# A decoder layer with a routed feed-forward part: the last layer normalisation as scale and shift on ScalarE

### What does this kernel compute?

```python
def _layernorm(x, axis=-1, eps=1e-05):
    m = jnp.mean(x, axis=axis, keepdims=True)
    v = jnp.var(x, axis=axis, keepdims=True)
    return (x - m) / jnp.sqrt(v + eps)
...
    x = _layernorm(x + _L0_attn_ref(x, ...), axis=-1)
    x = _layernorm(x + _L0_xattn_ref(x, ctx_1024, ctx_1024, mask_Bx1x1xS2_ik0, ...), axis=-1)
    x = _layernorm(x + _L0_ffn_ref(x, L0_ffn_router_w, L0_ffn_up_proj, L0_ffn_down_proj), axis=-1)
    return x
```

### What does the change do?

The six normalisations of the sorted batches and the two of the dense ones leave VectorE, where each was one operation (x - mean) * inverse root, with two scalars per token. They become one ScalarE activation, Identity with a scale (the inverse root) and a bias (the shift) per token. The shift, minus mean times inverse root, is a third small operation on POOL behind the two of the inverse root, so that the counts of these semaphores go from 2 to 3 for each batch. The text of the steps is unchanged: the steps S.finish and C.store, which VectorE had, are now ScalarE's, at the same places. The normalisations after the two attention parts stay on VectorE.

```diff
--- before.py
+++ after.py
@@ -263,7 +263,7 @@
         ys = sb("ys", [ROWS, 2, D])
         yg = wex[0:T, 2, 0:4 * D].rearrange("p (n m d) -> p n m d", n=2, m=2)
         accs = wex[0:T, 1, 0:2 * D].rearrange("p (n d) -> p n d", n=2)
-        sts, mvs, rss = sb("sts", [T, 6]), sb("mvs", [128, 2]), sb("rss", [128, 2])
+        sts, mvs, rss = sb("sts", [T, 6]), sb("mvs", [128, 2]), sb("rss", [128, 3])
         yos = wex[0:T, 0, 0:2 * D].rearrange("p (n d) -> p n d", n=2)
         grouped = nc.dram_tensor("grouped", [(E + 1) * REGION, D], F32).ap()
         g01 = sb("g01", [T, 2, E])
@@ -278,7 +278,7 @@
         acc = sb("acc", [T, 2, D])
         stc = sb("stc", [T, 6])
         mvc = sb("mvc", [128, 2])
-        rsc = sb("rsc", [128, 2])
+        rsc = sb("rsc", [128, 3])
         yo = sb("yo", [T, 2, D])
 
 
@@ -349,12 +349,12 @@
         hst_mm, hsh_ready, hsl_ready = count("hst_mm"), count("hsh_ready"), count("hsl_ready")
         sdn_mm, ys_ready = count("sdn_mm"), count("ys_ready")
         accs_ready, sts_ready, mvs_ready = count("accs_ready", 2), count("sts_ready"), count("mvs_ready")
-        rss_ready, yos_ready = count("rss_ready", 2), count("yos_ready")
+        rss_ready, yos_ready = count("rss_ready", 3), count("yos_ready")
 
         hd_high, hd_low = count("hd_high", E), count("hd_low", E)
         up_mm, th_ready, w1_ready, hd_ready = (count(n, E) for n in ("up_mm", "th_ready", "w1_ready", "hd_ready"))
         dn_mm, acc_ready = count("dn_mm", E), count("acc_ready", E)
-        stc_ready, mvc_ready, rsc_ready = count("stc_ready"), count("mvc_ready"), count("rsc_ready", 2)
+        stc_ready, mvc_ready, rsc_ready = count("stc_ready"), count("mvc_ready"), count("rsc_ready", 3)
         y_ready = count("y_ready")
 
         shift_row = sem("shift_row")
@@ -948,8 +948,19 @@
                     act.wait_ge(block_out[p], 16 * (j // 2))
                 nc.scalar.copy(ys[:, p], pd[:, 0:D]).then_inc(ys_ready.sem, 1)
 
+            def s_finish(b, p):
+                act.wait_ge(rss_ready.sem, rss_ready.at(b))
+                act.wait_ge(ys_out.sem[p], ys_out.back(b, p))
+                nc.scalar.activation(yos[:, p], accs[:, p], ACT.Identity, bias=rss[0:T, 2:3],
+                                     scale=rss[0:T, 1:2]).then_inc(yos_ready.sem, 1)
+
             def c_store(b, p):
                 at = SORTED + b
+                act.wait_ge(rsc_ready.sem, rsc_ready.at(b))
+                if b >= 2:
+                    act.wait_ge(y_out.sem[at % 2], 16 * (b // 2))
+                nc.scalar.activation(yo[:, at % 2], acc[:, (E - 1) % 2], ACT.Identity, bias=rsc[0:T, 2:3],
+                                     scale=rsc[0:T, 1:2]).then_inc(y_ready.sem, 1)
                 act.wait_ge(y_ready.sem, y_ready.at(b))
                 act.dma_start(out[bass.ds(at, 1)].rearrange("o t d -> (o t) d"), yo[:, at % 2]).then_inc(y_out.sem[at % 2], 16)
 
@@ -978,6 +989,7 @@
                 ("A", "pack"): a_pack, ("B", "shift"): b_shift, ("B", "gather"): b_gather, ("T", "turn"): b_turn, ("T", "turn_x"): b_turn_x,
                 ("C", "route2"): c_route2, ("C", "store"): c_store, ("C", "earlier"): c_earlier, ("C", "router"): c_router,
                 ("S", "turn_x"): s_turn_x, ("S", "up"): s_up, ("S", "turn"): s_turn, ("S", "down"): s_down,
+                ("S", "finish"): s_finish,
             } | {("W", str(e)): w_split(e) for e in range(E)}
               | {("B", f"unit{u}"): b_unit(u) for u in range(QUADS * NC)}
               | {("C", f"up_b{e}"): tanh(e) for e in range(E)} | {("C", f"split{e}"): high(e) for e in range(E)})
@@ -1231,10 +1243,6 @@
                 dve.wait_ge(yos_ready.sem, yos_ready.back(b))
                 statistics(b, accs[:, p], sts, mvs, sts_ready, mvs_ready)
 
-            def s_finish(b, p):
-                dve.wait_ge(ys_out.sem[p], ys_out.back(b, p))
-                normalized(b, accs[:, p], mvs, rss, rss_ready, yos[:, p], yos_ready)
-
             def gated(e):
 
                 def step(b, p):
@@ -1275,12 +1283,6 @@
                 dve.wait_ge(acc_ready.sem, acc_ready.at(b))
                 statistics(b, acc[:, (E - 1) % 2], stc, mvc, stc_ready, mvc_ready)
 
-            def c_store(b, p):
-                at = SORTED + b
-                if b >= 2:
-                    dve.wait_ge(y_out.sem[at % 2], 16 * (b // 2))
-                normalized(b, acc[:, (E - 1) % 2], mvc, rsc, rsc_ready, yo[:, at % 2], y_ready)
-
             def w_split(e):
 
                 def step(b, p):
@@ -1305,9 +1307,9 @@
                 ("B", "shift"): b_shift, ("T", "normalize"): b_normalize, ("T", "output"): b_output, ("T", "apply"): b_apply,
                 ("T", "turn_x"): b_turn_x, ("T", "logits"): b_logits,
                 ("C", "route1"): c_route1, ("C", "route2"): c_route2, ("C", "route3"): c_route3, ("C", "route4"): c_route4,
-                ("C", "route5"): c_route5, ("C", "route6"): c_route6, ("C", "route7"): c_route7, ("C", "finish"): c_finish, ("C", "store"): c_store,
+                ("C", "route5"): c_route5, ("C", "route6"): c_route6, ("C", "route7"): c_route7, ("C", "finish"): c_finish,
                 ("C", "place"): c_place, ("C", "router"): c_router, ("C", "table"): c_table, ("S", "turn_x"): s_turn_x, ("S", "up"): s_up, ("S", "turn"): s_turn,
-                ("S", "combine"): s_combine, ("S", "finish"): s_finish,
+                ("S", "combine"): s_combine,
             } | {("W", str(e)): w_split(e) for e in range(E)}
               | {("B", f"max{h}"): b_max(h) for h in range(H)}
               | {("C", f"hidden{e}"): hidden(e) for e in range(E)} | {("C", f"gated{e}"): gated(e) for e in range(E - 1)})
@@ -1321,6 +1323,11 @@
                 nc.gpsimd.tensor_scalar(rs[:, 0:1], mean_var[:, 1:2], LN_EPS, 1.0, ALU.add, ALU.mult).then_inc(rsr.sem, 1)
                 pool.wait_ge(rsr.sem, rsr.at(b, 1))
                 nc.gpsimd.tensor_tensor(rs[:, 1:2], rs[:, 0:1], pick[:, 2 + E:3 + E], ALU.pow).then_inc(rsr.sem, 1)
+
+            def root_and_shift(b, mv, mean_var, rs, rsr):
+                inverse_root(b, mv, mean_var, rs, rsr)
+                pool.wait_ge(rsr.sem, rsr.at(b, 2))
+                nc.gpsimd.tensor_scalar(rs[:, 2:3], mean_var[:, 0:1], rs[:, 1:2], -1.0, ALU.mult, ALU.mult).then_inc(rsr.sem, 1)
 
             def a_k_features(b, p):
                 for i in range(2):
@@ -1377,7 +1384,7 @@
                 return step
 
             def c_finish(b, p):
-                inverse_root(b, mvc_ready, mvc, rsc, rsc_ready)
+                root_and_shift(b, mvc_ready, mvc, rsc, rsc_ready)
 
             def c_scatter(b, p):
                 pool.wait_ge(x2_ready.sem, x2_ready.at(b))
@@ -1398,7 +1405,7 @@
                                                  ).then_inc(gathered.sem[p], 16)
 
             def s_combine(b, p):
-                inverse_root(b, mvs_ready, mvs, rss, rss_ready)
+                root_and_shift(b, mvs_ready, mvs, rss, rss_ready)
```

### What does the profiler show before the change?

The page is one execution under the profiler, slowest core; times in us unless marked ns, Lnnn a source line. Parts: engine busy times, 40 slices in busy tenths (PEclk is TensorE's granted clock), DMA queues, the critical chain, the costliest instruction groups (busy, mean ns, idle before and its releaser), DMA issues.

```text
span 323.5 us, 8333 instructions
## 1 busy us (share of the span) xinstructions
PE 278.2 (86%) x2942; PEld 204.7 (63%) x2942; DVE 215.9 (67%) x581; ACT 179.0 (55%) x388; POOL 117.3 (36%) x168
## 2 busy tenths in 40 slices
PE   4663988999989989989989998689998998988782
PEld 4342756757667767767767765455666666887671
DVE  3503681483796796796796797826788464599985
ACT  1431627657875975876876864655444765431330
POOL 8431151213244153153253686500010000288762
PEclk9895598999999999999999999779999999999998
DMA  7539410069298087099282133121132211123111
GB/s 225 221 69 343 155 25 3 3 161 294 47 282 211 11 288 201 8 284 279 45 238 45 58 112 88 45 80 46 57 97 84 81 64 54 34 59 88 55 48 43
DMA packets 27737, 37.45 MB, mean 116 GB/s; under 512 B 3441, under 2 KB 23345, under 8 KB 27697
## 3 DMA queue, kind: packets, MB, share of 16 engines
q1 hardware_dynamic: 26290, 33.95, 35.4%
q0 software_dynamic: 1152, 2.75, 2.9%
q10 hardware_dynamic: 256, 0.23, 0.3%
HBM read 20.54 MB, written 11.73 MB: 100 GB/s over the span
## 4 chain that ended last, share of the span: by engine, by line
PE 46%; issue 20%; DVE 19%; POOL 9%; ACT 3%; DMA 1%; POOLq 0%; SPq 0%; DVEq 0%; ACTq 0%
DVE mx L1056 6%; PE pa L491 5%; PE ppv L613 4%; PE pu L590 4%; PE ps L626 4%; PE pu L721 3%; PE pa L563 2%; PE pa L540 2%; POOL grouped L1388 2%; PE pa L511 2%; DVE wex_l L1288 2%; PE pa L529 2%; PE pu L768 2%; PE pu L599 2%; PE pd L788 2%
## 5 line engine op out<-in xcount | busy, mean ns | idle before, releaser
L1056 DVE TENSOR_REDUCE mx<-pu 112x1 f32<-112x375 f32 x112 | 56.4, 540 | 8.1 <-PE pu L590 7.9
L884 ACT ACTIVATE pr<-ps 125x448 f32<-125x448 f32 x96 | 47.5, 544 | 10.4 <-PE ps L626 8.0
L590 PE MATMUL pu<-kp,qp 128*112 128x375 f16 x112 | 34.2, 356 | 6.5 <-DVE mx L1056 4.6
L626 PE MATMUL ps<-qp,kp 128*125 128x224 f16 x192 | 32.0, 279 | 2.2 <-ACT pr L884 1.8
L1328 POOL TENSOR_SCALAR kf<-kf 128x512 f32<-128x512 f32 x16 | 16.3, 1020 | 35.3 <-ACT kf L835 34.7
L626 PEld LDWEIGHTS ps<-qp,kp 128*125 128x125 f16 x192 | 20.6, 141 | 11.2 <-ACT pr L884 5.9
L590 PEld LDWEIGHTS pu<-kp,qp 128*112 128x112 f16 x112 | 14.1, 133 | 21.2 <-DVE mx L1056 14.8
L613 PE MATMUL ppv<-pr,vx 125*17 125x112 f32 x768 | 26.9, 272 | 0.0
L1376 POOL TENSOR_TENSOR hd_l<-hd,hd_h 128x224 f16<-128x224 f32 x16 | 10.3, 655 | 42.8 <-ACT hd_h L927 42.6
L1348 POOL TENSOR_TENSOR kc_l<-kc,kc_h 128x750 f16<-128x750 f32 x8 | 12.5, 1558 | 34.9 <-ACT kc_h L828 34.8
L491 PE MATMUL pa<-x_both_in,wqk 128*128 128x112 f32 x128 | 19.0, 312 | 4.4 <-DMA wqk<-in_w_q 4.4
(11 more groups left out here) (218 smaller groups left out, 701.9 us busy)
## 6 DMA issues: line engine op xcount, KB each, us to landing
grouped<-zero SPq DMA_DIRECT2D x9, 768.0 KB, 9.7
wex<-in_w_experts SPq DMA_DIRECT2D x8, 768.0 KB, 6.9
vx<-in_ctx_rows SPq DMA_DIRECT2D x8, 408.0 KB, 3.2
kc<-in_ctx_cols SPq DMA_DIRECT2D x8, 375.0 KB, 8.7
kp<-kc_h SPq DMA_DIRECT2D x64, 46.9 KB, 4.6
xb<-grouped SPq DMA_DIRECT2D x18, 128.0 KB, 2.0
grouped<-ys SPq DMA_DIRECT2D x18, 128.0 KB, 1.7
x_both_in<-in_x_both SPq DMA_DIRECT2D x8, 240.0 KB, 8.6
```

The source lines that it names most:

```text
L590: nc.tensor.matmul(max_banks(b)[h % 2][0:T, 0:S2], qp[:, p, h // 2, h % 2], kp[:, p, h // 2], start=True, stop=True).then_inc(max_mm.sem, 1)
L626: mm = nc.tensor.matmul(psc[u % 2][0:CH, n * 2 * T:(n + 1) * 2 * T], kp[:, p, 2 * q + n, c * CH:(c + 1) * CH], qp[:, p, 2 * q + n].rearran ...
L884: nc.scalar.activation(pr[:, u % NP], psc[u % 2][0:CH, 0:4 * T], ACT.Exp, scale=1.0 / 16.0).then_inc(p_ready.sem, 1)
L1056: nc.vector.tensor_reduce(mx[:, h:h + 1], max_banks(b)[h % 2][0:T, 0:S2], AX_X, ALU.max).then_inc(max_ready.sem, 1)
```

### How fast was the old version?

| what | value |
|---|---|
| median of 3 runs | 325.69 us (324.51 to 326.87) |
| the profiled execution, own time | 325.74 us |
| span of its trace | 323.5 us |
| PE busy | 278.2 us (86%) |
| DVE busy | 215.9 us (67%) |
| ACT busy | 179.0 us (55%) |
| POOL busy | 117.3 us (36%) |
| chain that ended last, shares | PE 46%, issue 20%, DVE 19%, POOL 9%, ACT 3% |

### What was expected?

VectorE was taken to set the pace at the first normalisations (busy 9.51 of 10 us), TensorE from 307 to 316 us. Terms 2.0 - 0.7 + 0.2 + 0.4 = 1.9 us over 325.7 gave 327.6 us, range 325.0 to 329.8.

### Did it help?

Change in run time: +0.9%.

The changed kernel took 329.11 us (median of 9 runs, 327.54 to 330.64), the kernel before 325.37 us beside it (9 runs, 324.51 to 326.87). The ratio is 1.009, 95% interval 1.0061 to 1.0118: about 0.9% slower. The two medians lie 3.7 us apart; the ratios given here are not their quotients.

A forecast was written before the change was run, and what follows sets the result against it.

The forecast's parts named there:

- Blocking: First sorted batch: ScalarE waits for the shift ahead of the tanh of up_b5, so VectorE's product w starts 2.0 us late.
- Give-back: First two sorted batches: normalisations taken off VectorE, which sets the pace there, give back about 0.7 us.
- First store: First store of an unsorted batch: ScalarE reaches it behind a tanh; the accumulation reusing its source waits some 0.2 us longer.
- End: Last two chains: one more POOL operation in each, ahead of the last normalisation, adds about 0.4 us.
- later sorted batches find their roots ready: Sorted batches after the first ones: inverse roots are ready when ScalarE reaches the normalisations; no cost was put on them.

### Why the prediction held in direction and range, and which of its terms were off

The main cause of the loss is the place in ScalarE's queue at which the first sorted batch is normalised. ScalarE waits there 4.50 us for the shift, in front of a tanh that VectorE needs, and VectorE loses 2.04 us. With that one step moved behind the work that was ready, and everything else of the change kept, the kernel took 325.86 us, 1.0006 of the kernel before (0.9978 to 1.0034), against 1.009 for the change. With that one normalisation alone on ScalarE, and the other seven on VectorE, it took 328.13 us, 1.0087 (1.0053 to 1.0121).

- The forecast was 327.6 us, slower by 0.6%, range 325.0 to 329.8; measured were 329.11 us and 0.9%. Direction and range held; the range, 4.8 us, is wider than the effect, so that it held says little. The terms were 2.0 us of blocking, 0.7 us given back by removed VectorE operations, 0.2 us at the first store of a dense batch and 0.4 us at the end, 1.9 in sum. By the traces, from the first sorted batch's statistics to the end, the change cost 3.34 us and so more than the sum: 2.08 up to the statistics just ahead of the first store (18.95 us after the first statistics, before 16.87), 0.64 from there to the last statistics, and 0.62 at the end.
- Blocking, 2.0 us: held. VectorE's product behind the tanh starts 2.12 us later against its statistics (289.28 less 288.69 before, 292.40 less 289.69 after is 0.59 and 2.71 us). This came from laying the rows of three engines over the written order of steps: before, the tanh ran at 287.50, and the value that would now stand in front of it was ready only at 290.11.
- Give-back, 0.7 us: the step that failed. VectorE's busy 9.51 us of 10 was read as "any operation removed shortens the path". Counted from the first sorted batch's statistics, the second's came 2.34 us later than before (6.39 us against 4.05) and the third's 2.53 us later (12.50 against 9.97), where 1.3 was forecast: nothing net came back. The rows show three things that took its place.
  - VectorE's own operations grew. Pushed back by the blocking, the two gated sums of the second batch ran beside POOL's low half of the hidden layer and took 0.98 and 0.71 us, where before they ran beside POOL's gather and took 0.48 us each: 0.73 us more, against 0.41 us for the operation removed. They took 0.98 and 0.71 us again in the other two kernels with this blocking, and 0.48 each with the step moved. Why they take longer there no run isolates.
  - The clock. The blocking left TensorE idle for 1.78 us, and the granted clock in the stretch behind fell from 1.00 to 0.83; in the kernel with the first batch alone on ScalarE a pair of 256-column matmuls took 0.63 us at the lower level against 0.38. The page TensorE: Matmul & The Clock Gate of the Trainium skill (Part 1: The HAM clock gate) describes this, a clock set by how busy the engine has just been; the trace agrees, 1.00 before the gap and 0.83 over the ten microseconds behind it. The prediction had left the clock out. At one place the price can be read: until 298.23 VectorE waited 0.30 us for matmul pairs that took 0.53 to 0.65 us, for the most part at the lower level. In the kernel with the two stores back on VectorE, which does the same work up to there, these pairs took 0.38 to 0.39 us, and VectorE did not wait. But the clock is not the main part of the loss: at a mean clock of 0.946 to 0.950 over the execution, four executions of the kernel with the first batch alone on ScalarE took 327.15 to 328.74 us, nine of the kernel before 324.60 to 326.75.
  - POOL. Without blocking and with the clock at 1.00 (the step moved) the third batch's statistics came 0.77 us earlier than before, so something did come back, helped by that batch's two sums, which took 0.48 us each, before 0.93 and 0.71. At VectorE's product hd behind them only 0.15 us was left: it had waited 0.35 us for the low half, and TensorE 1.2 us in that stretch. VectorE's wait for the low half also appears with the third POOL operation alone (0.40 us at 303.73) and nowhere in this part of the kernel before. The 0.28 us that was left just ahead of the first store went at the two stores.
- First store, 0.2 us: mis-sized. The accumulation that follows starts 1.20 us after the preceding statistics (308.64 to 309.84) against 0.61 before (305.56 to 306.17): 0.6 us. The prediction put the normalisation directly behind a tanh and took it for 0.41 us; it took 0.59, and the sums it reads could not be overwritten before.
- End, 0.4 us: mis-sized. It measured 0.62 us (2.31 against 1.69 us from the last statistics to the end of the normalisation): 0.43 with the two shifts, 0.27 us each and not 0.19, and 0.19 for a ScalarE operation of 0.60 us where VectorE's was 0.41. The price of the ScalarE operation had been taken as equal to VectorE's. The forecast that later sorted batches find their roots ready missed for the last one, for which ScalarE waited until 323.55 us with nothing else to do.
- The work itself, without the place, is a lesser cost. With the third POOL operation alone added, and VectorE normalising, the kernel took 327.32 us, 1.0037 (1.001 to 1.0065); in its trace the loss is 0.54 us at the first store and 0.46 at the end, and none ahead of them. With the two dense stores back on VectorE and the rest of the change kept it took 327.73 us, 1.0061 (1.0031 to 1.009).

How much of the lost give-back is the longer sums, the clock or POOL's third operation no run separates; all three are in the rows. Nor is its size firm: in the trace with the two stores back the third batch's statistics came 1.92 us later than before, against 2.53 in the changed kernel, after the same work.

### What carries over to other kernels?

Moving an operation to an idle engine moves its wait too: before it is moved, compare the time at which its inputs are ready with the times at which the engine now runs the steps behind that place, and put it behind the last of them that is ready earlier. A busy share of 95% does not say that a removed operation comes off the time: the next engine in the loop, here POOL with its small operations in chains, can stand close behind, and an operation that is pushed to another moment can take longer beside what then runs (here 0.98 for 0.48 us). An operation changes its price with the engine and its operands, so take that of an operation with the same operands on that engine.

### What did the runs show of the hardware?

ScalarE's Identity with scale and bias read per token took 589 to 602 ns on 112x256, while its cast of 128x224 without such operands took 0.37 to 0.39 us and the same normalisation on VectorE 0.38 to 0.41 in seven of its eight places before. The page ScalarE: Activation LUTs of the Trainium skill (What ACT_TABLE_LOAD costs) gives for an activation 186 ns plus 0.833 ns for each element of a row, and about 93 ns for each operand read per partition; an estimate from it is 186 + 213 + 186 = 585 ns for the normalisation and, if the cast is priced like an activation, 186 + 187 = 373 ns for the cast. The traces agree to about 3% for the normalisation and about 5% for the cast.

The shift, a POOL operation on 128x1 with one scalar operand per partition, took 0.26 to 0.27 us, the one with two constants mostly 0.19 us.
